# Value projection of the first attention with tokens on partitions, four blocks of weights at a time, and the key projection ahead of the last two query steps

## The diff under test

The values' weights are loaded and turned for four blocks at once, and a matmul then has a tile of 128 context tokens as its stationary operand and 512 features (four blocks) as its moving one, so that a value tile comes out with tokens on partitions. Sixteen such tiles of six matmuls are made: tiles 0 to 3 of the first four blocks in the opening, tiles 4 to 7 in round 1, and all eight of the last four blocks in round 5, behind the last query step. The transposes of the values and the extra copy of them are gone. In every round the keys are projected between q(5) and q(6). The turned value weights lie where two of the six buffers for scanned weights were.

```diff
-        SCANS = 6
+        SCANS = 4
...
-        vnat = at("vnat", SCR + 4096, [P, BP, P], F32)
+        vnat = [at(f"vnat{i}", SCR + 2048 * i if i < 4 else WB + 12288 + 2048 * (i - 4), [P, 4 * P], F32)
+                for i in range(BP)]
...
-        kvnat = at("kvnat", WB + 20480, [P, 2, C], F32)
-        kvt = [at("kvt_hi", WB + 22528, [P, 2, KC, P], F32R), at("kvt_lo", WB + 24576, [P, 2, KC, P], F32R)]
+        knat = at("knat", WB + 20480, [P, C], F32)
+        kwt = [at("kwt_hi", WB + 22528, [P, KC, P], F32R), at("kwt_lo", WB + 24576, [P, KC, P], F32R)]
+        vwt = [at(f"vwt{part}", OT + 57344 + 4096 * part, [P, KC, 4, P], F32R) for part in range(2)]
...
-            def kv_weight_transposes(t):
-
-                pe.wait_ge(kvnat_in, t * 32 + 32)
-                for s in range(2):
-                    transpose_group([kvnat[:, s, m * P:(m + 1) * P] for m in range(KC)])
+            def key_weight_transposes(t):
+
+                pe.wait_ge(knat_in, t * 16 + 16)
+                transpose_group([knat[:, m * P:(m + 1) * P] for m in range(KC)])
+
+            def value_weights(group, k):
+                return [wvnat[:, 4 * group + m, k * P:(k + 1) * P] for m in range(4)]
+
+            def value_tile(i, s, n):
+
+                for k in range(KC):
+                    for cp, wp in ((0, 0), (0, 1), (1, 0)):
+                        last = nc.tensor.matmul(pj[s][n][:, :], ct[cp][:, k, i * P:(i + 1) * P], vwt[wp][:, k, :, :],
+                                                start=(k == 0 and cp == wp), stop=(k == KC - 1 and cp == 1))
+                last.then_inc(v_full, 1)
 
...
+                if p == 0:
+                    pe.wait_ge(v_ready, BP if t < 4 else 2 * BP)
...
-            kv_weight_transposes(0)
+            key_weight_transposes(0)
             keep_clock(8)
             wait_norm()
-            project(0, [k_[:, 1] for k_ in kvt], ct, range(KC), KC)
-            project(1, [k_[:, 0] for k_ in kvt], ct, range(KC), KC)
+            project(1, kwt, ct, range(KC), KC)
+            pe.wait_ge(wv_in[0], 16)
+            transpose_group(value_weights(0, 0))
+            spare_group(value_weights(0, 1))
             weight_rows_scaled(0)
             weight_group(0)
             spare_group([wnat[:, 4 + m, :] for m in range(4)])
+            value_made = groups_made()
             tile_transposes(0, 2)
             tile_transposes(0, 3)
-            wait_groups(groups_made())
+            tiles = groups_made()
+            wait_groups(value_made)
+            value_tile(0, 0, 0)
+            value_tile(1, 0, 1)
+            wait_groups(tiles)
             pe.wait_ge(v_ready, 1)
             project(0, wt[0], xt, range(2), KD, (0,))
+            pe.wait_ge(k_ready, 1)
+            value_tile(2, 1, 0)
             tile_transposes(0, 4)
             project(0, wt[0], xt, (2, 3), KD, (0,))
             tile_transposes(0, 5)
...
             tile_transposes(0, 7)
             tiles = groups_made()
             project(0, wt[0], xt, (7,), KD, (0,))
+            value_tile(3, 1, 1)
             wait_groups(tiles)
+            pe.wait_ge(v_ready, 2)
             project(0, wt[0], xt, range(4), KD, (1,))
             weight_rows_scaled(1)
             weight_group(0)
+            begun = groups_made()
             weight_group(1)
             project(0, wt[0], xt, range(4, KD), KD, (1,))
 
...
 
...
-                if attend:
-                    pe.wait_ge(k_ready, t)
-                else:
-                    wait_transposed()
-                    pe.wait_ge(k_ready, t)
+                wait_groups(begun)
+                pe.wait_ge(k_ready, t)
+                if not attend:
+                    pe.wait_ge(v_ready, 4)
+                whole = groups_made()
                 q = lambda k: project(u, wt[u], xt, (k,), KD)
                 q(0)
-                kv_weight_transposes(t)
+                key_weight_transposes(t)
+                keys_made = groups_made()
                 q(1)
                 scores(0, t - 1)
                 q(2)
...
                     probs_transposes(0, t - 2, 0)
                     probs_transposes(0, t - 2, 1)
                 q(3)
+                wait_groups(whole)
                 q(4)
                 if attend:
                     values_product(0, t - 2, 0, 1)
                     values_product(0, t - 2, 1, 0)
                 q(5)
+                if t == 3:
+                    pe.wait_ge(wv_in[1], 16)
+                    for k in range(KC):
+                        transpose_group(value_weights(1, k))
+                pe.wait_ge(q_ready, t)
+                if t in (2, NB - 2):
+                    pe.wait_ge(v_ready, BP if t == 2 else 2 * BP)
+                wait_groups(keys_made)
+                project(1 - u, kwt, ct, range(KC), KC)
                 q(6)
                 next_weights(t)
+                made = groups_made()
                 q(7)
                 weight_group(1)
-                kv_products(t, u)
+                if t in (1, NB - 3):
+                    value_tiles(t, u)
+                return made
 
             def next_weights(t):
 
...
                     pe.wait_ge(wnat_in, 16 * NB + 16)
                 weight_group(0)
 
-            def kv_products(t, u):
-                pe.wait_ge(kv_hi, t * 2 + 2)
-                pe.wait_ge(v_ready, t)
-                keys, values = [[k_[:, s] for k_ in kvt] for s in range(2)]
-                project(1 - u, keys, ct, range(KC), KC)
+            def value_tiles(t, u):
+
                 pe.wait_ge(q_ready, t + 1)
-                project(u, values, ct, (0,), KC)
-                value_transposes(0)
-                project(u, values, ct, (1,), KC)
-                value_transposes(1)
-
-            cross_round(1, 1, False)
+                first, done = (4, 0) if t == 1 else (0, BP)
+                for i in range(first, BP):
+                    if i >= first + 2:
+                        pe.wait_ge(v_ready, done + i - 1)
+                    value_tile(i, u, i % 2)
+
+            begun = cross_round(1, 1, False)
             for t in range(2, NB):
-                cross_round(t, t % 2, True)
+                begun = cross_round(t, t % 2, True)
 
 
 
...
...
-                if p == 0:
-                    pe.wait_ge(v_ready, NB)
-                    value_transposes(0)
-                    value_transposes(1)
...
-            load_w(kvnat[:, 0, :], rows_of(wkv, 0), kvnat_in)
-            load_w(kvnat[:, 1, :], rows_of(wkv, NB), kvnat_in)
+            load_w(knat[:, :], rows_of(wkv, 0), knat_in)
             for i in range(2, 4):
                 load_tile(i)
             load_w(flat, rows_of(wq, 0), wnat_in)
+
+            def load_value_weights(group):
+                rows = wkv[(NB + 4 * group) * P:(NB + 4 * group + 4) * P, :]
+                load_w(wvnat[:, 4 * group:4 * group + 4, :], rows.rearrange("(t p) c -> p t c", p=P), wv_in[group])
+
+            load_value_weights(0)
...
+            def take_value_tile(i, s, n, group):
+                act.wait_ge(v_full, BP * group + i + 1)
+                nc.scalar.activation(vnat[i][:, :], pj[s][n][:, :], ACT.Copy).then_inc(v_ready, 1)
 
             def deviations(n, quarter):
                 act.wait_ge(var_ready, 4 * n + quarter + 1)
...
-            kv_weight_high()
+            key_weight_high()
             weight_row_squares(0)
             deviations(0, 1)
             weight_rows_up(0)
-            take_projection(0, vT, v_ready)
+            value_weight_high(0)
+            value_weight_high(1, True)
             weight_high(0, 0)
             weight_high(0, 1, True)
+            take_projection(1, kT, k_ready)
             norm(0, (2, 3))
+            take_value_tile(0, 0, 0, 0)
+            take_value_tile(1, 0, 1, 0)
             deviations(0, 2)
-            take_projection(1, kT, k_ready)
+            take_value_tile(2, 1, 0, 0)
             norm(0, (4,))
             deviations(0, 3)
             norm(0, (5,))
             weight_row_squares(1)
...
+                if t == 3:
+                    for k in range(KC):
+                        value_weight_high(k)
+                take_projection(1 - u, kT, k_ready)
+                if t < NB - 1:
                     weight_high(1 - u, 0)
                     weight_high(1 - u, 1)
                 else:
                     act.wait_ge(scaled, 2)
                     out_weight_high(0)
                 take_projection(u, qT, q_ready, q_scale[:, t, 1:2])
-                take_projection(1 - u, kT, k_ready)
-                take_values(0)
-                take_projection(u, vT, v_ready)
+                if t in (1, NB - 3):
+                    for i in range(4 if t == 1 else 0, BP):
+                        take_value_tile(i, u, i % 2, t // 4)
                 if not attend:
-                    act.wait_ge(wv_in, 16)
+                    act.wait_ge(wv_in[1], 16)
                     row_squares(wvnat, NB)
 
...
-            kv_weight_low()
+            key_weight_low()
```

(56 more changed lines are left out.)

## What the kernel has to compute

```python
def cross(x, ctx, Wq, Wkv, Wout):       # x 16x64x1024, ctx: the first 64 rows of 16x1601x256 count (causal)
    q = layernorm(x) @ Wq.T             # 1024x1024 by 1024x1024
    k, v = split(ctx @ Wkv.T)           # 1024x256 by 256x1024, each
    s = where(causal, q @ k.T / sqrt(64), min)   # 16 heads of 64
    return (softmax(s) @ v) @ Wout.T
x = x + cross(x, ctx, Wq, Wkv, Wout)
x = x + self_attention(layernorm(x))    # one key and value head
x = x + ffn(x)                          # ternary weights, squared relu, rms norm
```

## The kernel as it stood

| | before |
|---|---|
| median of 3 runs | 1001.89 us (1001.51 to 1002.19) |
| the profiled execution | 1001.27 us, span 999.3 us |
| PE busy | 981.7 us (98%) |
| DVE busy | 684.4 us (68%) |
| ACT busy | 525.8 us (53%) |
| share of the chain that ended last, PE | 88% |
| granted clock of PE | 1.00 |

### One profiled run, no edit

The page is one execution under the profiler, slowest core; times in us unless marked ns, Lnnn a source line. Parts: engine busy times, 40 slices in busy tenths (PEclk is TensorE's granted clock), DMA queues, the critical chain, the costliest instruction groups (busy, mean ns, idle before and its releaser), DMA issues.

```text
span 999.3 us, 20781 instructions
## 1 busy us (share of the span) xinstructions
PE 981.7 (98%) x8826; PEld 699.6 (70%) x8826; DVE 684.4 (68%) x1141; ACT 525.8 (53%) x912; POOL 264.7 (26%) x136
## 2 busy tenths in 40 slices
PE   8799999999999999999999999999999999999998
PEld 7456666688995555588985444444447999999997
DVE  6645455554375799968988999999977664655501
ACT  4687777431133455552237787787887443433410
POOL 2100000000028110101234556557565322222200
PEclk9999999999999999999999999999999999999999
DMA  9345341011210532323325234233336545546331
GB/s 284 138 135 191 118 139 53 22 44 58 65 47 26 156 105 77 85 75 107 106 99 229 96 137 137 98 124 124 108 107 199 181 135 193 180 141 212 135 116 43
DMA packets 67692, 120.63 MB, mean 121 GB/s; under 512 B 5840, under 2 KB 36560, under 8 KB 67472
## 3 DMA queue, kind: packets, MB, share of 16 engines
q1 hardware_dynamic: 67600, 119.30, 36.2%
HBM read 93.85 MB, written 25.17 MB: 119 GB/s over the span
## 4 chain that ended last, share of the span: by engine, by line
PE 88%; DVE 6%; issue 3%; ACT 1%; POOL 1%; DMA 0%; DVEq 0%; SPq 0%; POOLq 0%
PE pj L856 22%; PE pj L805 22%; PE pj L440 21%; PE pj L631 11%; PE tr L407 7%; PE sc L494 2%; PE sc L517 2%; DVE xs L1753 1%; PE sc L427 1%; DVE wb L1704 1%; DVE gsum L1701 1%; POOL xnat L349 1%; DVE stats L1759 1%; DMA xs<-in_x 0%; DVE expo L1716 0%
## 5 line engine op out<-in xcount | busy, mean ns | idle before, releaser
L856 PE MATMUL pj<-ternP,hsplit 128*128 128x256 bf16 x2048 | 228.1, 273 | 0.0
L372 POOL TENSOR_TENSOR wb<-wb,gscale 128x1024 bf16<-128x1024 bf16 x64 | 124.1, 1939 | 372.0 <-DVE wb L1706 372.0
L856 PEld LDWEIGHTS pj<-ternP,hsplit 128*128 128x128 f16 x2048 | 199.2, 98 | 22.6
L631 PE MATMUL pj<-owt,ot_hi 128*128 128x256 f16 x1024 | 169.8, 273 | 0.6 <-DVE xs L1753 0.6
L805 PE MATMUL pj<-xf_lo,ternP 128*128 128x512 f16 x512 | 154.9, 379 | 0.0
L805 PE MATMUL pj<-xf_hi,ternP 128*128 128x512 f16 x512 | 154.9, 379 | 0.0
L440 PE MATMUL pj<-xt_hi,wboth 128*128 128x512 f16 x512 | 146.8, 380 | 3.2 <-DVE xt_lo L1435 2.8
L631 PE MATMUL pj<-owt,ot_lo 128*128 128x256 f16 x512 | 139.6, 273 | 0.0
L1267 ACT ACTIVATE turned<-tr,up 128x128 bf16<-128x128 bf16 x256 | 69.3, 382 | 98.4 <-PE tr L407 98.4
L1701 DVE TENSOR_REDUCE gsum<-wb 128x16 f32<-128x1024 bf16 x64 | 77.6, 1213 | 48.5 <-ACT wb L1252 48.3
L631 PEld LDWEIGHTS pj<-owt,ot_hi 128*128 128x128 f16 x1024 | 99.2, 98 | 12.5 <-issue 0.6
(11 more groups left out here) (171 smaller groups left out, 1366.4 us busy)
## 6 DMA issues: line engine op xcount, KB each, us to landing
wf<-in_L_ffn_W_fc SPq DMA_DIRECT2D x32, 512.0 KB, 4.0
ternary_kept<-turned SPq DMA_DIRECT2D x64, 256.0 KB, 2.0
ternP<-ternary_kept SPq DMA_DIRECT2D x64, 256.0 KB, 2.9
wf<-in_L_ffn_W_proj SPq DMA_DIRECT2D x32, 512.0 KB, 4.8
scan<-in_L_attn_w_qkv SPq DMA_DIRECT2D x9, 512.0 KB, 5.6
xs<-in_x SPq DMA_DIRECT2D x8, 512.0 KB, 10.4
wnat<-in_L_xattn_Wq SPq DMA_DIRECT2D x8, 512.0 KB, 3.3
scan<-in_L_xattn_Wout SPq DMA_DIRECT2D x8, 512.0 KB, 6.3
```

Source lines behind the costliest of these rows:

```text
L372: nc.gpsimd.tensor_tensor(part, part, gscale[u][:, :].unsqueeze(2).to_broadcast([P, GR, GROUP]), ALU.mult).then_inc(tern_ready, 1)
L631: last = nc.tensor.matmul(part, ot[op][:, k, i * P:(i + 1) * P], owt[pair][:, :, wp, k, :], start=(k == 0 and op == wp and i % 2 == 0), st ...
L856: last = nc.tensor.matmul(pj[s][n][:, (i % 2) * WIDE:(i % 2 + 1) * WIDE], hsplit[:, blk, part, i * P:(i + 1) * P], ternP[c // 2 % 2][:, :, ...
```

## Expected

The prediction took TensorE to bound the kernel through the first attention. Its terms, -7.0 - 3.3 + 1.0 + 4.1 + 1.2 + 1.0 = -3.0 us, gave 998.9 us, between 995.5 and 1001.6.

## On the chip

About level: a run takes 0.45% more time than it did.

| | before | after |
|---|---|---|
| median | 1001.75 us (1001.37 to 1002.19, 14 runs) | 1006.56 us (1002.88 to 1007.78, 14 runs) |
| ratio | | 1.0045, 95% interval 1.0037 to 1.0053 |
| profiled execution, its span | 1001.27 us, 999.3 us | 1007.78 us, 1005.8 us |
| granted clock of TensorE, mean | 1.00 | 0.991 |

The kernel is slower by 4.8 us, and its times now lie 4.9 us apart where they lay 0.8 us apart. The profiled execution is the slowest of the 14, so its trace shows somewhat more loss than the median. The spread goes with the clock: over the 14 runs the mean granted clock goes from 0.991 and 0.992 in the four slowest to 0.996 in the fastest, and the span times this clock is 996 to 998 us in all of them.

A forecast was written before the change was run, and what follows sets the result against it.

The forecast's parts named there:

- Transposes gone: In the rounds: the value transposes, eight for each of eight blocks, 64 in all, no longer take TensorE time; 7.0 us saved.
- one block's value matmuls moved out of the rounds: Twelve value matmuls and four weight transposes go into the opening, mostly into holes; 3.3 us off the rounds.
- The opening 1.0 us later: In the opening VectorE is full and gets two low parts for half a key/value pair less; ends about 1.0 us later.
- The first value tile behind the query copy: In rounds 1 and 5 the first value tile waits until the queries are copied out; 4.1 us lost.
- After round 7: After round 7 the last scores wait for the query copy, some weight transposes before them; about 1.2 us lost.
- The last scan: With four scan buffers, round 6's fifth scan loads late, delaying ScalarE and half a values product; about 1.0 us lost.
- The first query weights just in time: In the other rounds the first query weights come just in time, with no loss in the sum.

## Looking back

### Why the prediction was wrong

The forecast was 998.9 us, 3.0 us faster; measured were 1006.56 us, 4.8 us slower. The main cause is that the new order leaves TensorE with waits, after each of which its granted clock was down at 0.50 for some us. With those waits filled by dead transposes (of a constant, read by nobody) and nothing else changed, the kernel took 1000.82 us with a clock of 1.00: the low clock cost 5.7 us, more than the whole loss of 4.8 us against before. Without it the change would have been about 1 us faster. Two steps of the forecast failed: it put the clock at nothing, and it took the wait after round 7 to be 1.2 us for the query copy, where it was 3.98 us for a load of weights.

- **Transposes gone, 7.0 us, and one block's value matmuls moved out of the rounds, 3.3 us.** Right but for 0.2 us: the forecast moved four weight transposes into the opening, by the diff it is six (ten for four), so the second term is 3.5 us. A round that makes no value tiles took 17.8 us from one values product to the next, where it took 21.6. By the forecast's own terms it should lose 12 matmuls (2.86 us), one block's transposes (0.88) and two weight transposes (0.22), 3.96 us in all; it lost 3.8.
- **The opening 1.0 us later.** Too small. The first scores of round 1 started at 53.42 us for 49.63, 3.8 us later. With the waits filled they started at 51.69 us, 2.1 us later than before: that is the delay without the clock. Of the 1.7 us between the two traces, 0.65 stood there already at the transposes that end the wait for the low part of the value weights (25.51 us for 24.86); behind them the clock cost 1.1 us. The moved work, 3.5 us, was taken to fall mostly in holes. But that new wait of 2.1 us took the holes' place: TensorE's waits from 10 to 50 us fell only from 6.0 to 4.6 us, and 3.5 - 1.4 is the 2.1 us of delay.
- **The first value tile behind the query copy, 4.1 us in two rounds.** Right as a wait: 1.84 us each. Not foreseen was the half clock behind each, at most 1.7 us a time. With only the first value tiles written to the bank pair that the keys had left, so that they needn't wait for the copy of the queries, the kernel took 997.98 us, 8.6 us less.
- **After round 7, 1.2 us.** This is the step that failed in size and in kind. It took the last scores' wait for the query copy as what comes last there. What came last was the load of the second block of output weights: it has one buffer with the first block, started at 200.29 us, and TensorE waited 3.98 us. Before, 5.5 us of key and value work stood between that load and its use; the change took it away, and the forecast counted its time as gained without asking what it covered. With a buffer of its own for that block, the kernel took 1002.18 us, 4.4 us less.
- **The last scan, 1.0 us.** About 0.4 us. Its transfer lasted 5.11 us and ScalarE waited 2.05 us for it, but the values product of round 6 only stretched from 1.09 to 1.5 us (171.95 to 173.45 us).
- **The first query weights just in time.** Right: no wait of TensorE stands at the start of a round.
- **The clock.** In no term, and worth 5.7 us: the largest part of the miss. The page before has the highest digit for the clock in every slice, and the window around a wait of 1.78 us in the opening has 1.00, and the forecast left it so, with waits that it made longer itself.

The sum with measured waits is -7.0 - 3.5 + 2.1 + 3.7 + 4.0 + 0.4 = -0.3 us, and -0.3 + 5.7 = 5.4 us with the clock, for 4.8 measured. The run with a full clock, about 1 us faster than before, lies within 1 us of the first.

A gate between the 2.4 GHz source and the array lets fewer pulses through according to how busy TensorE has lately been: so the Trainium skill, "TensorE: Matmul & The Clock Gate", section "What's actually happening". The traces agree: they show its two levels, 1.00 and 0.50, with the fall inside or right behind a wait.

The Trainium skill advises in "DMA: Bandwidth & Descriptors", section "Rules for kernel authors", to issue a transfer early, compute, and wait for it late. The kernel before did so for the output weights, with 5.5 us of work between; the change moved the compute away from between the two, and 3.98 us of wait came.

With three of these things mended at once (the buffer, the bank pair, and the square root of tiles 4 and 5 ahead of two copies on ScalarE), and a buffer for the last scan, the kernel took 995.20 us, 6.5 us less than before. So the new projection is worth something; the order of the work around it lost it.

### What to carry to other kernels

Before matmuls are taken out or moved, look up what ran beside them: every transfer issued and every copy begun ahead of them, and used behind them, was covered by them. Put a price on a new wait of TensorE twice, for its length and for the clock behind it, and look at the spread of the times, which grew sixfold here. Where such a wait can't be avoided, dead transposes in it are a cheap test, and here they were a gain of 5.7 us. Mending the causes of three of the waits, and the last scan, gave more: 11.4 us.

### What the runs showed of the hardware

Waits of 1.84 us behind a full stretch were enough: the granted clock stood at 1.00 through the wait that ends at 68.24 us and at 0.50 in the two us from 70.

```profile
66.00:68.00 2.00, 0.40 (x4) 0.16 (x2) 0.96 (x3) 1.57 (x3) 0.00 (x0) 1.00 0.00 0
68.00:70.00 2.00, 1.76 (x7) 1.45 (x8) 1.93 (x3) 0.19 (x1) 0.00 (x0) 0.90 0.77 256
70.00:72.00 2.00, 2.00 (x7) 1.54 (x6) 0.43 (x1) 0.60 (x1) 0.00 (x0) 0.50 0.02 6
72.00:74.00 2.00, 2.00 (x8) 1.64 (x7) 0.00 (x0) 0.60 (x1) 0.00 (x0) 0.75 0.00 0
```

But the same wait doesn't always do it. In the trace with a buffer of its own for the second block of output weights, the wait of round 5 was as long, 1.84 us, and the clock stayed at 1.00:

```profile
140.00:160.00 20.00, 18.16 (x85) 13.52 (x84) 5.14 (x7) 9.28 (x16) 0.00 (x0) 1.00 0.00 0
```

In the trace of the kernel before it stayed so across 1.78 us in the opening; over 24 later runs of that kernel the mean clock was 0.998 in six. So the times of the changed kernel spread by 4.9 us although the program is the same, and they follow the mean clock, from 1002.88 us at 0.996 to 1007.78 us at 0.991. What decides in which run a wait lowers the clock wasn't tested.

Dead transposes were enough to keep the clock up: with 17, 17, 19 and 36 of them in the four waits, it was 1.00 in all four windows.
